# A one-core attention and expert kernel: first expert weights loaded ahead of the fills, the last batch's statistics ahead of the expert tiles, result loads spread

## The chip, the cores and the metric

The kernel runs on one core of a Trainium2 chip. The metric is the time of one execution on the device in microseconds (us); less is better. TensorE is called PE here, VectorE DVE, ScalarE ACT, GpSimd POOL. SyncE (SP) computes nothing in this kernel and only issues DMAs; POOL issues the indirect ones.

## The reference

Input x has 4 batches of 1024 tokens of 128 features, in float32. Two layers follow each other.

```python
# layer 1: attention with a sigmoid in place of the softmax
x1 = layernorm(x)
q, k, v = x1 @ Wq.T + bq, x1 @ Wk.T + bk, x1 @ Wv.T + bv
attn = sigmoid(layernorm(q) @ layernorm(k).T / sqrt(128) - log(1024))
x = x + layernorm(((attn @ v) @ Wo.T + bo) * layerscale)
# layer 2: 8 experts, the best 2 for each token, inner width 512
n = layernorm(x)
w = softmax(n @ gate_w.T + expert_bias)       # keep the 2 largest, scale them to sum 1
y = sum over the 2 chosen e of  w[e] * (gelu(n @ w_up[e].T) @ w_down[e].T)
x = x + layernorm(layernorm(y) + n)
```

## The kernel before

The program is one hand-written order. A list named `plan` is built once, and each engine walks it and emits its own part of every entry; so an engine does its work in the order of the list, and what it waits for is a semaphore.

**Front and attention.** A batch has 8 tiles of 128 tokens. After a short setup, `plan` runs over J = 0 to 31 (4 batches by 8 key tiles): `scores(J)` (L652 to L654), the sigmoid on ACT (L623) and `pv(J - 1)` (L750). Between them lie small steps of the next batch (`qkv` L693 on PE, L942 to L948 on DVE) and the turning of the 8 experts' weights: `wu` (L717, from `stage_up`) and `wd` (L721, from `stage_dn`). The first `wu` comes right behind `scores(0)`. `stage_up` and `stage_dn` have two buffers each; SP loads experts 0 and 1 at the start and each later one when the expert two before it is turned (L372 to L376). Ahead of them SP issues the small weights, the four batches of x (L361, L367), and then, at L371, two fills that write 2,535 KB each: the row for "no token" into every row of the sorted buffers `xs[0]` and `xs[1]` in HBM. Only the scatter below needs them.

**Routing.** The tokens fall into two halves of 16 tiles. For each half the steps `nT` (turn the normalised tokens, L709), `lg` (logits, L713), `rt` (counts, L725) and nine pieces of DVE work (`CHOOSE` and `SLOTS`) give every token two slots. POOL then scatters the half's token records with 32 indirect DMAs (L488) into `xs[h]`, which sorts them by expert.

**Expert tiles.** Each half has FT = 39 tiles of 128 sorted rows, 78 in all. For tile t PE does `up(t)` (8 matmuls, L766), turns the input of tile t + 2 (L757) and does `down(t - 1)` (8 matmuls, L775). ACT does the gelu (L587) and a copy of the turned input (L590). DVE copies the result of tile t - 1 out of PSUM into one of OUTS = 28 `yo` buffers (L1061), and `down(t)` waits for the copy of t - 2. POOL scatters each `yo` to HBM with one indirect DMA (L495). SP has one loop over t: it waits until `up(t)` is done, copies the expert's weights for tile t + 4 into one of 4 `w_tile` buffers (L427, 256 KB within SBUF) and loads the sorted input `xin` of tile t + 5 (L400, 64 KB). Before the first load of a half it waits for all 32 scatters of that half. With each half's fourth input it also loads `goes_to` (L404), 39 KB in pieces of 8 bytes.

**The last batch beside the tiles.** Attention of the last batch ends when most of the first half's scatter is done. Its residual and statistics are cut into ten pieces `last_0` to `last_9`: 0 to 7 are DVE work (line range L839 to L904), 8 and 9 the normalisation on ACT (L577). `work` puts piece n behind expert tile n, then `nT` behind tile 10, `lg` 11, `rt` 13 and the routing of half 1 behind 11 to 19. POOL has the turn for the second scatter in front of `scatter_y(0, 15)` (`ROUTED_AT - 1`).

**Results.** Each half's results come back in four parts of 512 KB (`load_results`, L388). Those of half 0 are loaded all four in the loop of SP at t = BESIDE - 3 = 53, and their final arithmetic (`pieces`: mix L1087, square L1104, and so on, 24 pieces) is spread by DVE over tiles 56 to 77. Half 1 is done after the last tile, as the tail.

Of the kernel before, what the change touches and what calls it, by code (L numbers as in the profile page):

```python
# [25 lines left out]
P = 128  # L26
# [20 lines left out]
def build_program(nc, x, Wq, bq, Wk, bk, Wv, bv, Wo, bo, layerscale, gate_w, expert_bias, w_up, w_down, out):  # L47
    B, S, D = x.shape
    E, I, _ = w_up.shape
# [3 lines left out]
    HALVES = 2  # L53
# [4 lines left out]
    FT = (HT * P * TOPK + E * (P - 1)) // P  # L58
# [6 lines left out]
    BESIDE = FT + 17  # L65
    ROUTED_AT = 16
# [12 lines left out]
    REC = D + 2  # L79
    xs = [nc.dram_tensor(f"sorted_x{h}", [FT * P, REC], F32, kind="Internal").ap() for h in range(HALVES)]  # L80
# [5 lines left out]
    with ExitStack() as ctx:  # L86
# [29 lines left out]
        no_token = sb("no_token", [P, 1, REC])  # L116
# [192 lines left out]
        work = {n: [("own", (name, B - 1), None)] for n, name in enumerate(LAST)}  # L309
        work[10] = [("step", NJ, ("nT", B - 1, 0)), ("step", NJ, ("nT", B - 1, 1))]  # L310
        work[11] = [("step", NJ, ("lg", B - 1, 0))]
        for n, name in enumerate(CHOOSE[:2] + SLOTS[:5] + CHOOSE[2:] + SLOTS[5:]):
            work.setdefault(11 + n, []).append(("own", (name, HALVES - 1), None))
        work[13].insert(0, ("step", NJ, ("rt", HALVES - 1, 0)))
        for i in range(STEPS):
# [4 lines left out]
        pieces = [("mix", 0), ("mix", 1), ("square", 0), ("mix", 2), ("square", 1), ("mix", 3), ("square", 2), ("square", 3), ("std a", 0),  # L320
                  ("std b", 0)]
# [32 lines left out]
        def _(sp):  # L354
# [11 lines left out]
            for b in range(1, B):  # L366
                sp.dma_start(X[:, b * BT:(b + 1) * BT, :], x_t[:, b * BT:(b + 1) * BT, :]).then_inc(x_loaded[b], 16)  # L367

            sp.wait_ge(consts, 4)
            for h in range(HALVES):  # L370
                sp.dma_start(xs[h].rearrange("(r p) d -> p r d", p=P), no_token[:, :, :].to_broadcast([P, FT, REC])).then_inc(cleared, 16)  # L371
            for e in range(E):  # L372
                if e >= 2:
                    sp.wait_ge(step_done, number[("wd", e - 2, 0)] + 1)
                sp.dma_start(stage_up[:, e % 2, :, :], w_up[e].rearrange("(c p) h -> p c h", p=P)).then_inc(up_loaded[e % 2], 16)
                sp.dma_start(stage_dn[:, e % 2, :], w_down[e]).then_inc(dn_loaded[e % 2], 16)  # L376

# [55 lines left out]
            for t in range(STEPS + 1):  # L433
# [4 lines left out]
                if t == BESIDE - 3:  # L438
                    for q in range(PARTS // 2):
                        load_results(q)  # L440
# [762 lines left out]
```

## Time and profile before

| | us |
|---|---|
| median of 3 runs | 440.59 (440.24 to 442.02) |
| the profiled execution | 437.8 |
| its span | 436.1 |

| engine | busy us | share of the span |
|---|---|---|
| PE | 338.6 | 78% |
| DVE | 212.4 | 49% |
| ACT | 177.7 | 41% |
| POOL | 145.4 | 33% |

The median is 2.8 us above the profiled execution. The kernel goes through stages with different limits: setup, attention until about 212 us, a wait for the first scatter until 224, the expert tiles until 398, and the tail. The share of an engine over the whole span says little; each stage has to be read for what ends last in it.

### The profile page before, as it was taken

To read this page: it belongs to the slowest core of one execution; us is meant where nothing else is said; L and a number is where in the kernel's file an instruction comes from. 1 tells how busy PE (TensorE), PEld (TensorE's weight loads), DVE (VectorE), ACT (ScalarE), POOL (GpSimd) and SP (SyncE) were. 2 spreads that over 40 slices of the span, in tenths; PEclk is the share of its full clock that TensorE was granted. 3 is DMA by queue.
4 is the path that set the end of the run, shared out by engine and by line. 5 is a ranking of instruction groups with operands and counts; after the bars stand their busy time and mean duration, and the time that the engine had idled before them with its cause. 6 is when DMAs were issued, how large, how long until landed. Compare 5 with 4: busy or idle time off the path is not lost.

```text
span 436.1 us, 7304 instructions
## 1 busy us (share of the span) xinstructions
PE 338.6 (78%) x2057; PEld 272.3 (62%) x2057; DVE 212.4 (49%) x1012; ACT 177.7 (41%) x403; POOL 145.4 (33%) x174
## 2 busy tenths in 40 slices
PE   5752999989898979999349999998789949994000
PEld 4341566546565547665239999998789949994000
DVE  3671655468257954764406376111011135763693
ACT  3652164416731661736314725433134404432350
POOL 3000000000000000377724436777777764554021
PEclk9965899999989996999759999999899969998555
DMA  5999101010101001014146546674766785654511
GB/s 154 247 201 189 45 6 50 0 48 2 48 0 48 2 0 48 21 50 151 53 55 203 191 140 220 198 228 160 169 231 221 251 282 186 214 185 140 179 48 48
DMA packets 66517, 53.54 MB, mean 123 GB/s; under 512 B 16328, under 2 KB 53200, under 8 KB 66480
## 3 DMA queue, kind: packets, MB, share of 16 engines
q1 hardware_dynamic: 61936, 43.70, 36.2%
q0 software_dynamic: 4544, 9.38, 6.7%
q8 instruction: 19, 0.31, 0.3%
q14 instruction: 18, 0.15, 0.1%
HBM read 15.95 MB, written 16.66 MB: 75 GB/s over the span
## 4 chain that ended last, share of the span: by engine, by line
PE 40%; DVE 15%; POOL 14%; DMA 11%; issue 7%; ACT 6%; SPq 5%; DVEq 0%; POOLq 0%
POOL sorted_x L488 14%; PE psS L766 11%; PE psO L775 11%; PE psO L750 6%; DMA stage_up<-in_L_ffn_w_up_dram 5%; DMA xin<-sorted_x 4%; SPq L371 3%; DVE QK L942 2%; PE psS L757 2%; PE psW L713 2%; ACT QK L570 2%; PE psW L693 2%; PE psW L721 1%; PE psS L654 1%; PE psS L652 1%
## 5 line engine op out<-in xcount | busy, mean ns | idle before, releaser
L488 POOL DMA_INDIRECT sorted_x<-rec,slots x64 | 61.5, 961 | 196.1 <-DVEq L1031 177.2
L495 POOL DMA_INDIRECT results<-yo,rows x78 | 76.3, 978 | 60.9 <-DVE yo L1061 39.3
L775 PE MATMUL psO<-wdn,probs 128*128 x624 | 85.2, 281 | 1.6 <-ACT probs L587 1.4
L766 PE MATMUL psS<-xe,w_tile 128*128 128x128 f32 x624 | 86.1, 283 | 0.1
L587 ACT ACTIVATE probs<-psS 128x512 f32<-128x512 f32 x78 | 46.6, 597 | 94.2 <-PE psS L766 94.2
L775 PEld LDWEIGHTS psO<-wdn,probs 128*128 128x128 f32 x624 | 78.0, 196 | 3.1 <-issue 3.1
L766 PEld LDWEIGHTS psS<-xe,w_tile 128*128 128x128 f32 x624 | 79.3, 199 | 0.3 <-issue 0.3
L1061 DVE COPY yo<-psO 128x128 f32<-128x128 f32 x78 | 22.7, 291 | 107.8 <-PE psO L775 92.3
L623 ACT ACTIVATE probs<-psS,neg_log_s,r_k 128x1024 f32<-128x1024 f32 x32 | 38.5, 1202 | 63.3 <-PE psS L654 63.3
L750 PE MATMUL psO<-probs,V 128*128 128x512 f32 x128 | 62.2, 611 | 0.0
L757 PE MATMUL psS<-ident,xin 128*128 128x128 f32 x78 | 22.4, 289 | 22.2 <-DMA xin<-sorted_x 22.2
L652 PE MATMUL psS<-qT_hi,kT_hi 128*128 128x512 f32 x64 | 38.0, 593 | 0.0
L750 PEld LDWEIGHTS psO<-probs,V 128*128 128x128 f32 x128 | 23.4, 199 | 18.0 <-issue 16.6
L693 PE MATMUL psW<-w_qkv,xT 128*128 128x384 f32 x64 | 27.7, 541 | 4.8 <-DVE V L944 2.7
L590 ACT ACTIVATE xe<-psS 128x128 f32<-128x128 f32 x78 | 21.2, 272 | 23.6 <-PE psS L757 23.5
L942 DVE SCALAR_TENSOR_TENSOR QK<-psW,r_nx,b_row 128x256 f32<-128x256 f32 x32 | 15.5, 484 | 30.7 <-PE psW L693 29.9
L757 PEld LDWEIGHTS psS<-ident,xin 128*128 128x128 f32 x78 | 11.6, 149 | 23.2 <-issue 12.0
L654 PE MATMUL psS<-qT_hi,kT_lo 128*128 128x512 f32 x64 | 25.7, 401 | 0.0
L653 PE MATMUL psS<-qT_lo,kT_hi 128*128 128x512 f32 x64 | 25.5, 399 | 0.0
L693 PEld LDWEIGHTS psW<-w_qkv,xT 128*128 128x128 f32 x64 | 11.0, 201 | 18.5 <-DVE V L944 10.4
L652 PEld LDWEIGHTS psS<-qT_hi,kT_hi 128*128 128x128 f32 x64 | 12.4, 193 | 8.8 <-issue 6.9
L653 PEld LDWEIGHTS psS<-qT_lo,kT_hi 128*128 128x128 f32 x64 | 12.4, 193 | 8.6 <-issue 6.7
(192 smaller groups left out, 407.6 us busy)
## 6 DMA issues: line engine op xcount, KB each, us to landing
w_tile<-wup SPq DMA_DIRECT2D x78, 256.0 KB
sorted_x<-no_token SPq DMA_DIRECT2D x2, 2535.0 KB, 24.4
xin<-sorted_x SPq DMA_DIRECT2D x78, 64.0 KB
X<-in_L_attn_x_dram SPq DMA_DIRECT2D x4, 512.0 KB, 4.8
stage_up<-in_L_ffn_w_up_dram SPq DMA_DIRECT2D x8, 256.0 KB, 2.6
stage_dn<-in_L_ffn_w_down_dram SPq DMA_DIRECT2D x8, 256.0 KB, 2.9
QK<-results SPq DMA_DIRECT2D x4, 512.0 KB, 4.6
V<-results SPq DMA_DIRECT2D x4, 512.0 KB, 7.0
```

What stands on the lines that cost most here:

```text
L488: pool.indirect_dma_start(xs[h][:, :], bass.IndirectOffsetOnAxis(ap=slots[:, h, c, t:t + 1], axis=0), rec[:, h * HT + t, :], None).then_in ...
L495: pool.indirect_dma_start(zs_dram[h][:, :], bass.IndirectOffsetOnAxis(ap=rows[:, h, i:i + 1], axis=0), yo[:, t % OUTS, :], None).then_inc( ...
L587: act.activation(hT[:, t % 2, :], psU[:, t % 2, :], ACT.Gelu).then_inc(hT_ready, 1)
L623: act.activation(probs[:, J % 2, :], psS[:, J % 2, :], ACT.Sigmoid, bias=neg_log_s[:, 0:1], scale=r_k[:, b % 2, j:j + 1]).then_inc(probs_r ...
L652: pe.matmul(dst, lhs[0], rhs[0], start=True, stop=False)
L653: pe.matmul(dst, lhs[0], rhs[1], start=False, stop=False)
L654: return pe.matmul(dst, lhs[1], rhs[0], start=False, stop=True)
L693: ins = pe.matmul(W[:, 0:3 * P], xT[:, g * P:(g + 1) * P], w_qkv[:, :], start=True, stop=True)
L750: ins = pe.matmul(psO[:, cols], V[:, b % 2, j, :], probs[:, J % 2, cols], start=(j == 0), stop=(j == BT - 1))
L757: pe.transpose(psX[:, t % 2, :], xin[:, t % XINS, :], ident[:, :]).then_inc(xT_done, 1)
L766: ins = pe.matmul(psU[:, t % 2, part], w_tile[:, t % RING, part], xe[:, t % 2, :], start=True, stop=True)
L775: ins = pe.matmul(psY[:, t % 2, :], hT[:, t % 2, c * P:(c + 1) * P], w, start=(c == 0), stop=(c == IC - 1))
```

## The change

Three orders change; no instruction is added or taken away.

1. SP's order at the start: batch 1, the weights of experts 0 and 1, batches 2 and 3, and then the fills. Experts 2 to 7 follow as before.
2. `last_0` to `last_7` (all on DVE) come before the first expert tile; `last_8` and `last_9` (ACT) behind tiles 0 and 1, `nT` behind 2, `lg` 3, `rt` 5, and the nine routing pieces of half 1 behind 3 to 10. POOL's second scatter has its turn in front of `scatter_y(0, 6)`.
3. The four result loads of half 0 are issued at SP's loops 54, 56, 58 and 60, one each. `BESIDE` is 57, so the 24 pieces lie on tiles 57 to 77, and mix and square alternate part by part.

```diff
--- before.py
+++ after.py
@@ -62,8 +62,8 @@
     STEPS = TILES + 1
     XINS = 8
     OUTS = 28
-    BESIDE = FT + 17
-    ROUTED_AT = 16
+    BESIDE = FT + 18
+    ROUTED_AT = 7
     ROWS_AT = 1
     PACK = 7
     RING = 4
@@ -306,19 +306,19 @@
 
         plan += [("step", NJ, s) for s in (("pj", B - 1, 0), ("pj", B - 1, 1))]
         LAST = tuple(f"last_{n}" for n in range(10))
-        work = {n: [("own", (name, B - 1), None)] for n, name in enumerate(LAST)}
-        work[10] = [("step", NJ, ("nT", B - 1, 0)), ("step", NJ, ("nT", B - 1, 1))]
-        work[11] = [("step", NJ, ("lg", B - 1, 0))]
-        for n, name in enumerate(CHOOSE[:2] + SLOTS[:5] + CHOOSE[2:] + SLOTS[5:]):
-            work.setdefault(11 + n, []).append(("own", (name, HALVES - 1), None))
-        work[13].insert(0, ("step", NJ, ("rt", HALVES - 1, 0)))
+        plan += [("own", (name, B - 1), None) for name in LAST[:-2]]
+        work = {0: [("own", (LAST[-2], B - 1), None)], 1: [("own", (LAST[-1], B - 1), None)]}
+        work[2] = [("step", NJ, ("nT", B - 1, 0)), ("step", NJ, ("nT", B - 1, 1))]
+        work[3] = [("step", NJ, ("lg", B - 1, 0))]
+        work[5] = [("step", NJ, ("rt", HALVES - 1, 0))]
+        for name, i in zip(CHOOSE[:2] + SLOTS[:5] + CHOOSE[2:] + SLOTS[5:], (3, 4, 5, 6, 6, 7, 8, 9, 10)):
+            work.setdefault(i, []).append(("own", (name, HALVES - 1), None))
         for i in range(STEPS):
             plan.append(("expert", i, None))
             plan += work.get(i, [])
 
 
-        pieces = [("mix", 0), ("mix", 1), ("square", 0), ("mix", 2), ("square", 1), ("mix", 3), ("square", 2), ("square", 3), ("std a", 0),
-                  ("std b", 0)]
+        pieces = [(kind, q) for q in range(TAIL) for kind in ("mix", "square")] + [("std a", 0), ("std b", 0)]
         pieces += [(kind, q) for q in range(TAIL) for kind in ("norm", "square2")]
         pieces += [("std2 a", 0), ("std2 b", 0)] + [("out", q) for q in range(TAIL)]
         final_beside = {}
@@ -363,17 +363,25 @@
                 load_column(i, r).then_inc(row_loaded, 16)
             sp.dma_start(eb_row[:, :], expert_bias.rearrange("(a d) -> a d", a=1).to_broadcast([P, E])).then_inc(row_loaded, 16)
             sp.dma_start(gate_nat[:, :], gate_w).then_inc(gate_loaded, 16)
-            for b in range(1, B):
+            def load_batch(b):
                 sp.dma_start(X[:, b * BT:(b + 1) * BT, :], x_t[:, b * BT:(b + 1) * BT, :]).then_inc(x_loaded[b], 16)
 
-            sp.wait_ge(consts, 4)
-            for h in range(HALVES):
-                sp.dma_start(xs[h].rearrange("(r p) d -> p r d", p=P), no_token[:, :, :].to_broadcast([P, FT, REC])).then_inc(cleared, 16)
-            for e in range(E):
+            def load_expert(e):
                 if e >= 2:
                     sp.wait_ge(step_done, number[("wd", e - 2, 0)] + 1)
                 sp.dma_start(stage_up[:, e % 2, :, :], w_up[e].rearrange("(c p) h -> p c h", p=P)).then_inc(up_loaded[e % 2], 16)
                 sp.dma_start(stage_dn[:, e % 2, :], w_down[e]).then_inc(dn_loaded[e % 2], 16)
+
+            load_batch(1)
+            for e in range(2):
+                load_expert(e)
+            for b in range(2, B):
+                load_batch(b)
+            sp.wait_ge(consts, 4)
+            for h in range(HALVES):
+                sp.dma_start(xs[h].rearrange("(r p) d -> p r d", p=P), no_token[:, :, :].to_broadcast([P, FT, REC])).then_inc(cleared, 16)
+            for e in range(2, E):
+                load_expert(e)
 
             def load_results(q):
 
@@ -435,9 +443,8 @@
                     copy_weights(t + RING)
                 if t + XLEAD < TILES:
                     load(t + XLEAD)
-                if t == BESIDE - 3:
-                    for q in range(PARTS // 2):
-                        load_results(q)
+                if t - BESIDE + 3 in range(0, 2 * TAIL, 2):
+                    load_results((t - BESIDE + 3) // 2)
                 for kind, q in final_beside.get(t - 1, []):
                     if kind == "out":
                         store_final(q)
```

## Rows read from the trace of the kernel before

**Rows 1.** The page: busy tenths of PE in 40 slices of 10.9 us.
```profile
PE   5752999989898979999349999998789949994000
```

**Rows 2.** Chain of waits in order of time (start, length, what), the first 70 us.
```profile
20.85 20.87 DMA stage_up<-in_L_ffn_w_up_dram
```

**Rows 3.** Timeline of PE: start, us, instruction, idle before it and its releaser.
```profile
41.85 1.09 PE L717 MATMUL psW<-ident,stage_up 128*128 128x128 f32 x4 [7.68 <-DMA stage_up<-in_L_ffn_w_up_dram]
```

**Rows 4.** Windows: length, busy us (count) of five engines; granted clock, DMA share, GB/s.
```profile
30.00:34.00 4.00, 4.00 (x14) 3.06 (x12) 3.59 (x26) 2.68 (x4) 0.00 (x0) 0.50 1.23 223
...
41.80:46.40 4.60, 4.55 (x11) 2.76 (x12) 2.00 (x8) 0.60 (x1) 0.00 (x0) 0.56 0.21 69
...
320.00:344.00 24.00, 24.00 (x218) 24.00 (x217) 3.78 (x13) 9.18 (x24) 18.19 (x19) 1.00 0.70 229
...
349.50:355.50 6.00, 0.34 (x4) 0.15 (x2) 1.93 (x7) 0.60 (x1) 4.64 (x5) 0.79 0.99 339
```

**Rows 5.** Timeline of DVE: batch 2's statistics from first to last; 3: last_0's end, first tile copy.
```profile
191.51 0.17 DVE L830 TENSOR_SCALAR newton_v<-ss 128x8 f32<-128x8 f32 x1
...
201.22 0.22 DVE L859 SCALAR_TENSOR_TENSOR r_nx<-mv,r_nx 128x8 f32<-128x8 f32 x1
...
216.91 0.17 DVE L841 SCALAR_TENSOR_TENSOR r_qkp<-newton_t,r_qkp 128x8 f32<-128x8 f32 x1
230.88 0.29 DVE L1061 COPY yo<-psO 128x128 f32<-128x128 f32 x1 [13.81 <-PE psO L775]
```

**Rows 6.** Timeline of POOL: scatters of the halves 0 (four of them) and 1 (first, last).
```profile
191.14 0.96 POOL L488 DMA_INDIRECT sorted_x<-rec,slots  x1 [0.30 <-issue]
...
201.25 0.96 POOL L488 DMA_INDIRECT sorted_x<-rec,slots  x1 [0.30 <-issue]
...
211.34 0.96 POOL L488 DMA_INDIRECT sorted_x<-rec,slots  x1 [0.30 <-issue]
...
220.18 0.96 POOL L488 DMA_INDIRECT sorted_x<-rec,slots  x1 [0.30 <-issue]
...
264.64 0.96 POOL L488 DMA_INDIRECT sorted_x<-rec,slots  x1 [1.17 <-DVEq L1031]
...
303.78 0.95 POOL L488 DMA_INDIRECT sorted_x<-rec,slots  x1 [0.30 <-issue]
```

**Rows 7.** Timeline of ACT: the first of its two normalising pieces.
```profile
243.91 1.65 ACT L577 ACTIVATE rec<-X,r_nx 128x128 f32<-128x128 f32 x4
```

**Rows 8.** Timeline of DVE: result copies of tiles 34, 39, 40, 55, 57 and 77.
```profile
300.83 0.29 DVE L1061 COPY yo<-psO 128x128 f32<-128x128 f32 x1 [1.60 <-PE psO L775]
...
316.84 0.29 DVE L1061 COPY yo<-psO 128x128 f32<-128x128 f32 x1 [1.60 <-PE psO L775]
...
320.50 0.29 DVE L1061 COPY yo<-psO 128x128 f32<-128x128 f32 x1 [2.55 <-PE psO L775]
...
348.93 0.29 DVE L1061 COPY yo<-psO 128x128 f32<-128x128 f32 x1 [1.60 <-PE psO L775]
...
360.89 0.29 DVE L1061 COPY yo<-psO 128x128 f32<-128x128 f32 x1 [1.72 <-issue]
...
397.89 0.28 DVE L1061 COPY yo<-psO 128x128 f32<-128x128 f32 x1
```

**Rows 9.** Chain of waits, 296 to 365 us.
```profile
303.78 2.38 DMA sorted_x<-rec,slots
...
315.10 3.76 DMA xin<-sorted_x
...
347.40 8.00 DMA xin<-sorted_x
```

**Rows 10.** Timeline of SP (start, us of issue): w_tile of tile 38; two result loads.
```profile
298.16 0.49 SPq L427 DMA_DIRECT2D w_tile<-wup  x1
...
344.52 0.92 SPq L388 DMA_DIRECT2D QK<-results  x2
```

**Rows 11.** Line L388, the eight result loads: issue to landing.
```profile
DMA to landing us min/median/max: 3.9/5.6/8.2
```

## The prediction, made before the changed kernel was seen

> **What bounds the kernel now.** I read the busy slices of the page first: PE is at nine tenths nearly everywhere, so what can be won lies in its holes [rows 1]. There are four: the fourth slice (33 to 44 us), slices 20 and 21 (212 to 224), one or two tenths near 305 and 350, and the tail. For each hole I then read the chain of waits for what ended last, the timeline of PE for its length, and the timelines of SP, POOL and DVE for what stood in front of that. Where a hole lies inside the expert tiles I measure its price on the copies of the results, one a tile: undisturbed tiles are (348.93 - 320.50) / 15 = 1.895 us apart [rows 8], so whatever a pair of copies has above that is the price, the lower clock after the hole included.
>
> All terms are made against the profiled execution (437.8 us, span 436.1). The median stands 2.8 us above it; I take the same distance for the changed kernel. Times below are those of the trace before, so that a saving in front shifts everything behind it.
>
> **Part 1, weights ahead of the fills.** PE is ready for the first `wu` when its last scores end and stands 7.7 us for `stage_up` [rows 3]. The chain shows why: that load is issued at 20.85 us and lands 20.87 us later, behind the fills [rows 2]. Put ahead of them it is issued near 7 us with at most 1.5 MB in front of it and around it; the windows show 223 GB/s while the fills run [rows 4], so 1.5 MB are some 7 us: it lands by 16 us, 18 us before it is needed. So the whole 7.7 us goes. What is late next is nothing on SP: the fills are needed by the first scatter, eight steps of 1.26 us ahead of 191.14, that is at 181 us [rows 6], experts 2 and later wait for PE and not for a queue, batches 2 and 3 are needed after 70 us. DVE's statistics of batch 1 end just as the wait begins, and its first work behind it needs the matmuls of PE. Those run at half clock at present: 0.50 ahead of the hole and 0.56 behind it, for 4.6 us [rows 4]. Without the hole PE works on from about 30 us; between no gain and half of the 2.3 us that full clock would save (DVE's copies limit the rest), I take 0.5. **Part 1: -8.2 us (-7.7 to -8.9).** It is an engine-bound chain from there to the second layer, so the saving should reach the first scatter undiminished.
>
> **Part 2, the last batch's statistics and the routing.** Moved to the front of the tiles are DVE's `last_0` to `last_7`. Batch 2 did the same work in one piece, 191.51 to 201.44 = 9.9 us; `last_0` is done there already at 217.1 [rows 5], so about 8.5 us follow and end at 225.6. DVE is idle until its first result copy at 230.88 [rows 5]: cover 13.8 us, cost nothing. If the first scatter ended 5 us sooner the cover would be gone; nothing here moves it against this work. On ACT the two normalising pieces of 1.65 us [rows 7] come beside tiles 0 and 1, when PE runs slowly after its hole and ACT is mostly idle; they cost 0 to 0.5 us, I take 0. `nT`, `lg` and `rt` cost PE the same at tiles 2, 3 and 5 as at 10, 11 and 13. On DVE two pieces share tile 6; the copy behind them comes at most about 2 us late and has 2.8 us before a `down` needs it (two tiles less the 1 us of a `down`): 0, at worst 0.5.
>
> What it gives is the time of the second scatter. It starts at 264.64 and its last one is issued at 303.78 [rows 6], landed 2.4 us later [rows 9]; 31 steps of 1.263 us. SP wants it at 298.7, right behind the weight copy for tile 38 [rows 10]. Eight tiles sooner is 8 x 1.895 = 15.2 us, and the slots now share a tile with the places, up to 1.9 more: I take 16. It then lands at 290, 8.5 us before SP asks. Tiles 34 to 39 lost 316.84 - 300.83 - 5 x 1.895 = 6.5 us by it [rows 8]; they go in full. The next tile lost another 1.8 us (316.84 to 320.50) on an input that took 3.76 us behind `goes_to` [rows 9]. That load is issued in the same loop as before, so its loss may stay whole; but four inputs and three weight copies were crowded in front of it, so it may vanish. I take 0.8 of it back. **Part 2: -7.3 us (-6.0 to -8.3).**
>
> POOL's queue is what this moves past. Results 6 to 38 now wait behind the second scatter instead of 15 to 38. With 28 buffers the copy of tile 34 needs result 6, out at 248.6 + 32 x 1.263 + 4 = 293 against 300.8: 8 us of room. From the scatter's start POOL has 32 + 72 = 104 instructions at 1.263 = 131 us without a rest, so it could end at 380 and PE's last tile at about 383.5: POOL is 3 to 4 us from being the bound.
>
> **Part 3, result loads apart.** The four loads are issued together at 344.52 [rows 10]; the next inputs queue behind 2 MB, one takes 8.00 us [rows 9], DMA is 0.99 busy at 339 GB/s and PE does 0.34 us of work in 6 [rows 4]. Copies 55 to 57 stand 11.96 us apart instead of 3.79: 8.2 us lost [rows 8]. One load of 512 KB at that rate is 1.5 us of all DMA engines. The steady tiles use 0.70 of them [rows 4], so two tiles (3.8 us) have 1.1 us free: a load is nearly digested before the next, the backlog stays under 2.5 us. An input is issued about 1.2 us after `up(t)` (two issues of some 0.5 us each, [rows 10]) and is needed three tiles, 5.7 us, after it, so it may take 4.5 us. Its own part is an estimate: 8.00 less 2 MB at 339 GB/s (6.2 us) is 1.8 us, 2.5 with a weight copy ahead of it; with 1.5 of backlog it takes about 4. The first one is up to 1 us worse off, since SP first walks through 28 waits. I leave 0.7 us of stall (0 to 3). DVE: a mix follows the result copy that comes two and a half tiles (4.8 us) after `up(t)`, and its load is issued 1.7 us after `up(t)`: with the copy's 0.3 that is 3.4 us from issue to mix (5.3 for the first), and loads land after 3.9 to 8.2 us, all of them four at a time [rows 11]. So DVE will wait 0.5 to 2 us for three of them; a `down` feels it only when the mix (1.2) and the next copy (0.3) end later than 9.6 us after `up(t)`, from 9.6 - 1.7 - 1.5 = 6.4 us of landing on. Cost 0 here, 5 us if all took 8.2. The pieces squeezed from 22 into 21 tiles give at most 3 us in a tile once, inside the same slack. **Part 3: -7.5 us (-3 to -8.2).**
>
> **Sum.** 437.8 - 8.2 - 7.3 - 7.5 = 414.8 for the profiled execution, 440.6 - 23.0 = **417.6 us** for the median. The tail is untouched.
>
> **The rivals.**
> *A: the spread loads still hold up the inputs.* For it: the queue is SP's own and an input stands behind whatever is issued first, and at 0.70 share there is little room. Against it: a quarter of the load at a time. If half of the 8.2 us stays, 421.
> *B: POOL becomes the bound.* For it: 104 instructions in a row and only 3 to 4 us of room. It decides from the moment the second scatter starts later than about 252; each us beyond costs one. With routing done at 254 to 256, 420 to 422.
> *C: the front's saving shrinks,* because PE then meets another wait (DVE's 1.3 us a tile in the first `qkv` steps, or a weight load squeezed by the fills). If half is lost, 421.5.
> *D: DVE's work holds up POOL.* POOL would stand still while DVE computes beside the last scatters of half 0, from 217.1 to 221.1: up to 4.1 us later tiles, 421.7. The rows speak against it: eight scatters took 10.11 us with DVE busy (191.14 to 201.25) and eight took 10.09 with it idle (to 211.34) [rows 6]. The Trainium skill, page SBUF - State Buffer, section "Who interferes with whom", says that VectorE and GpSimd share one port pair as an exclusive lock and that descriptors written by GpSimd can starve behind VectorE; by that rule the change would pay this price, and by the trace it does not.
> *E: slower than before.* One mechanism: DVE waits for each spread load in front of a result copy, so PE stops at tiles 58, 60 and 62. It costs 3 x (L - 6.4) us for a landing time L and begins at 6.4; to eat the 23 us and 2.2 more, L must be 14.8. The longest seen is 8.2 [rows 11]. At such a landing, 443.
> *F: nothing is won.* Each hole is closed and another opens of the same length: 440.
>
> **How the numbers follow.** The forecast of 417.6 with its own range 415 to 420 gets 0.60; A 0.15, B 0.10, C 0.08, D 0.03, E 0.02, F 0.02. The floor is all holes closed in full with the best clock: 8.9 + 8.3 + 8.2 = 25.4, 415.2, and 1.5 us less for the spread of the runs: 413.7. Upward the range takes in A to D singly and a small loss beside it: 423.5. About what a measurement of this kernel can tell from no change is 0.5%, 2.2 us. Faster by more: 0.96; within it 0.02; slower 0.02.
>
> **What would show it.** Part 1: PE's idle time ahead of the first `stage_up` matmul is under 0.5 us and the ninth scatter starts near 183 (191.14 before). Part 2: `last_7` ends before the first result copy, the second scatter starts 16 us sooner relative to the first tile, and the copies 34 to 39 stand 1.9 us apart; left is a hole of about 1 us at tile 40. Part 3: inputs beside the result loads take 3 to 5 us and no PE hole over 1 us stands between tiles 54 and 64. B is shown by DVE or SP waiting for POOL's results near the end, A by idle PE behind `xin`. The prediction is wrong if the second scatter starts less than 8 us sooner, if a spread load takes over 7 us, or if a wait of PE that the trace before does not show appears between 30 and 180 us.

## The result and the profile after

| | before | changed | |
|---|---|---|---|
| median of four runs each, one chip, us | 441.30 (440.24 to 442.52) | 419.00 (416.72 to 420.31) | ratio 0.9496, interval 0.9453 to 0.9539 |
| profiled execution, us | 437.8 | 420.31 | -17.5 |
| its span, us | 436.1 | 418.6 | -17.5 |
| same two kernels, a second chip | 437.21 | 417.72 | 0.9525, 0.9489 to 0.9562 |
| and a third | 438.27 | 418.70 | 0.9562, 0.9536 to 0.9587 |

The ratios leave out an execution over 1.5% above the fastest of its kernel; that is one here, 420.96 us on the second chip.

The forecast of 417.6 (413.7 to 423.5) stands 1.4 us under the median of 419.0. The medians and the profiled executions must be read apart, though. Between the medians lie 22.3 us, between the two profiled executions only 17.5: that of before was 3.5 us under its median, that of the changed kernel 1.3 us over. The terms of the prediction add up to 23.0 and are to be held against 17.5.

The page of the changed kernel, busy tenths of PE and granted clock in 40 slices of 10.5 us (against [rows 1]):

```profile
span 418.6 us, 7296 instructions
...
PE   4759999899898969999419999999989989993000
...
PEclk9968999999789986999858999999999999998555
```

The hole of the fourth slice is gone, the step from the layers to the tiles (slices 20 and 21) stands, and the 7 and the 4 near the end have become 8 and 8, one slice each. Next, what PE does where it stood 7.68 us [rows 3]: timeline of PE (start, us, instruction).

```profile
33.47 0.63 PE L661 MATMUL psS<-qT_hi,kT_lo 128*128 128x512 f32 x1
33.90 1.06 PE L724 MATMUL psW<-ident,stage_up 128*128 128x128 f32 x4
34.75 2.92 PE L700 MATMUL psW<-w_qkv,xT 128*128 128x384 f32 x6
```

The first `stage_up` matmul begins as the last scores end, with no idle time. The first `pv` step of batch 0 behind it, on PE's timeline of the changed kernel:

```profile
43.05 1.88 PE L757 MATMUL psO<-probs,V 128*128 128x512 f32 x4
```

and of the kernel before:

```profile
51.61 1.88 PE L750 MATMUL psO<-probs,V 128*128 128x512 f32 x4
```

The result copies answer to [rows 5, 8]; timeline of DVE, the end of `last_7` and the copies of tiles 0, 34, 39, 40, 55, 57, 58, 60, 66 and 77 (in the brackets DVE's idle time before, and what ended it):

```profile
218.76 0.17 DVE L866 SCALAR_TENSOR_TENSOR r_nx<-mv,r_nx 128x8 f32<-128x8 f32 x1
223.92 0.29 DVE L1068 COPY yo<-psO 128x128 f32<-128x128 f32 x1 [5.00 <-PE psO L782]
...
293.71 0.29 DVE L1068 COPY yo<-psO 128x128 f32<-128x128 f32 x1 [1.60 <-PE psO L782]
...
303.19 0.29 DVE L1068 COPY yo<-psO 128x128 f32<-128x128 f32 x1 [1.60 <-issue]
...
307.25 0.29 DVE L1068 COPY yo<-psO 128x128 f32<-128x128 f32 x1 [2.95 <-PE psO L782]
...
336.64 0.29 DVE L1068 COPY yo<-psO 128x128 f32<-128x128 f32 x1 [1.60 <-PE psO L782]
...
340.90 0.29 DVE L1068 COPY yo<-psO 128x128 f32<-128x128 f32 x1
...
344.41 0.29 DVE L1068 COPY yo<-psO 128x128 f32<-128x128 f32 x1
...
349.62 0.29 DVE L1068 COPY yo<-psO 128x128 f32<-128x128 f32 x1
...
360.43 0.29 DVE L1068 COPY yo<-psO 128x128 f32<-128x128 f32 x1 [0.47 <-DVE f_ss L1111]
...
380.37 0.28 DVE L1068 COPY yo<-psO 128x128 f32<-128x128 f32 x1
```

Subtracting them from the copies of before makes the account of the whole change. What is won up to a place is the difference there:

| place | before | changed | won so far |
|---|---|---|---|
| first `pv` step of batch 0 | 51.61 | 43.05 | 8.56 |
| copy of tile 0 | 230.88 | 223.92 | 6.96 |
| tile 34 | 300.83 | 293.71 | 7.12 |
| tile 39 | 316.84 | 303.19 | 13.65 |
| tile 40 | 320.50 | 307.25 | 13.25 |
| tile 55 | 348.93 | 336.64 | 12.29 |
| tile 57 | 360.89 | 340.90 | 19.99 |
| tile 77 | 397.89 | 380.37 | 17.52 |

So part 1 brings 7.0 us, part 2 6.3 (up to tile 40), part 3 4.3 (from tile 40 to the end, with a loss of 0.96 at tile 53 in it that is not the loads', see below). The account rests on one profile of the kernel before, and its front varies too: in the profiles of parts 2 and 3 alone, whose order up to the end of attention is unchanged, the copy of tile 0 stands at 231.12 and 232.79, up to 1.9 us later than the 230.88 used here. Tiles 34 to 39 are 9.48 us apart = 5 x 1.895: that hole is closed entirely. The tail behind tile 77 takes 38.2 us as before. Time was given back at four places: at 110 us, at tile 40 (304 us), at tile 53 and from tile 57 on.

**At 110 us.** One step of the gate's logits for batch 0 costs more. Timeline of PE, changed kernel:

```profile
110.20 3.36 PE L720 MATMUL psW<-gate_T,xn2T 128*128 128x8 f32 x16 [1.43 <-ACT xn2T L561]
```

and the same step of the kernel before:

```profile
118.79 1.92 PE L713 MATMUL psW<-gate_T,xn2T 128*128 128x8 f32 x16 [1.43 <-ACT xn2T L554]
```

The wait ahead is the same; the sixteen small matmuls take 1.75 times as long. The windows around them (length, busy us and count of PE, PEld, DVE, ACT and POOL, granted clock, DMA share, GB/s) show a clock of 0.70 against 0.82:

```profile
108.00:114.00 6.00, 4.42 (x23) 4.25 (x24) 0.37 (x2) 2.06 (x4) 0.00 (x0) 0.70 0.00 0
```

```profile
117.00:123.00 6.00, 4.58 (x30) 3.80 (x29) 2.18 (x14) 2.84 (x5) 0.00 (x0) 0.82 0.00 0
```

More of the stretch ran at the lower of the two levels, 1.2 GHz instead of 2.4. The lead is 8.6 us at this step (118.79 - 110.20) and 6.9 at the next batch's (164.87 - 157.95): the step itself lost 1.4 us, and 1.7 are missing in every step behind it. A slow logits step isn't new: that of batch 1 takes 3.55 us in every profile of this case, the kernel before included.

**From 295 to 366 us.** The chain of waits (start, length, what) names two of the others, the `w_tile` issue with the input behind it, and the inputs beside the result loads (against [rows 9]):

```profile
298.64 2.59 SPq L435
301.28 4.34 DMA xin<-sorted_x
...
338.00 1.42 SPq L396
343.59 5.64 DMA xin<-sorted_x
```

PE stands for two of these inputs, and DVE for three of the loads (2.05, 2.13 and 0.61 us), of which the first is shown; timeline of PE:

```profile
344.29 0.33 PE L764 MATMUL psS<-ident,xin 128*128 128x128 f32 x1 [0.99 <-DMA xin<-sorted_x]
...
349.27 0.33 PE L764 MATMUL psS<-ident,xin 128*128 128x128 f32 x1 [0.51 <-DMA xin<-sorted_x]
```

and of DVE:

```profile
343.24 1.14 DVE L1094 SCALAR_TENSOR_TENSOR QK<-QK,gates 128x128 f32<-128x128 f32 x4 [2.05 <-DMA QK<-results]
```

The third is the 0.96 us at tile 53, where PE stands 0.69 us; timelines of PE and SP:

```profile
331.65 1.15 PE L782 MATMUL psO<-wdn,probs 128*128 x8 [0.69 <-issue]
...
333.54 0.37 SPq L396 DMA_DIRECT2D QK<-results  x1
```

That is ahead of the first result load, so the spread loads don't cause it. What PE waited for the profile doesn't show.

Behind it, the longest DMA on the chain is 5.64 instead of 8.00 us, and the window over the four loads shows PE at 14.2 of 16 us with the DMA engines 0.96 busy:

```profile
338.00:354.00 16.00, 14.24 (x120) 13.38 (x119) 9.84 (x54) 5.42 (x15) 12.09 (x13) 1.00 0.96 308
```

The eight result loads now land after these times (line L396, against [rows 11]):

```profile
DMA to landing us min/median/max: 3.6/5.6/7.0
```

The four spread ones by themselves (the same line, 333 to 347 us):

```profile
DMA to landing us min/median/max: 3.6/5.7/6.2
```

Last, POOL's timeline: the first scatter of half 0, the 31st and the last (the 32nd) beside DVE's work, the first and the last of half 1 (against [rows 6]), and one wait late in the tiles.

```profile
173.81 1.19 POOL L495 DMA_INDIRECT sorted_x<-rec,slots  x1 [169.02 <-DVEq L1038]
...
211.92 1.11 POOL L495 DMA_INDIRECT sorted_x<-rec,slots  x1 [0.30 <-issue]
213.34 0.96 POOL L495 DMA_INDIRECT sorted_x<-rec,slots  x1 [0.30 <-issue]
...
241.81 0.96 POOL L495 DMA_INDIRECT sorted_x<-rec,slots  x1 [2.31 <-DVEq L1038]
...
280.97 0.96 POOL L495 DMA_INDIRECT sorted_x<-rec,slots  x1 [0.30 <-issue]
...
353.59 0.96 POOL L502 DMA_INDIRECT results<-yo,rows  x1 [0.56 <-DVE yo L1068]
```

The second scatter begins 17.9 us behind the first tile's copy (241.81 - 223.92), before it was 33.8 (264.64 - 230.88): 15.9 us sooner. At 353.59 POOL waits for DVE again, so it has caught up and isn't the bound.

### The profile page after: what moved, and what is told of

It reads as the page before. It is cut to its first block, busy times and chain, and to the rows that moved or that the text cites. A ratio compares the mean times of both kernels' runs of the same rounds, so it can differ in the third digit from the quotient of the medians.

```text
span 418.6 us, 7296 instructions
## 1 busy us (share of the span) xinstructions
PE 335.2 (80%) x2057; PEld 269.9 (64%) x2057; DVE 213.9 (51%) x1012; ACT 177.4 (42%) x403; POOL 145.3 (35%) x174
## 4 chain that ended last, share of the span: by engine, by line
PE 52%; DVE 18%; POOL 7%; ACT 7%; issue 6%; DMA 5%; SPq 2%; DVEq 0%; POOLq 0%
PE psS L773 15%; PE psO L782 14%; POOL sorted_x L495 7%; PE psO L757 6%; DMA xin<-sorted_x 3%; DVE QK L949 3%; PE psW L720 2%; PE psS L764 2%; PE psW L700 2%; ACT QK L577 2%; DVE V L951 2%; PE psS L661 2%; PE psS L659 2%; PE psS L660 2%; PE psW L694 2%
## 5 line engine op out<-in xcount | busy, mean ns | idle before, releaser
L782 PE MATMUL psO<-wdn,probs 128*128 x624 | 83.4, 277 | 1.9 <-ACT probs L594 0.8
L773 PE MATMUL psS<-xe,w_tile 128*128 128x128 f32 x624 | 84.3, 279 | 0.2 <-ACT xe L597 0.2
L782 PEld LDWEIGHTS psO<-wdn,probs 128*128 128x128 f32 x624 | 76.1, 192 | 3.3 <-issue 3.1
L773 PEld LDWEIGHTS psS<-xe,w_tile 128*128 128x128 f32 x624 | 77.6, 196 | 0.4 <-issue 0.4
L764 PE MATMUL psS<-ident,xin 128*128 128x128 f32 x78 | 21.9, 283 | 15.2 <-DMA xin<-sorted_x 15.2
L700 PEld LDWEIGHTS psW<-w_qkv,xT 128*128 128x128 f32 x64 | 10.5, 193 | 18.5 <-DVE V L951 10.3
```

The costliest lines, as they stand in the source:

```text
L700: ins = pe.matmul(W[:, 0:3 * P], xT[:, g * P:(g + 1) * P], w_qkv[:, :], start=True, stop=True)
L764: pe.transpose(psX[:, t % 2, :], xin[:, t % XINS, :], ident[:, :]).then_inc(xT_done, 1)
L773: ins = pe.matmul(psU[:, t % 2, part], w_tile[:, t % RING, part], xe[:, t % 2, :], start=True, stop=True)
L782: ins = pe.matmul(psY[:, t % 2, :], hT[:, t % 2, c * P:(c + 1) * P], w, start=(c == 0), stop=(c == IC - 1))
```

## The experiments

The questions: does each part bring alone what the account gives it, or do they hang together; what costs the 2.2 us at tile 40; how much room does the second scatter have; and what holds up the inputs beside the result loads, how close they stand, how large each is, or the bytes themselves. The parts alone and the changed kernel beside them ran together on one chip (kernel before: 437.21 us). `goes_to` in four, the loads three tiles apart, the eight small loads and the routing eight tiles later ran on another (438.33), the other four on a third (438.27).

**Part 1 alone**, the kernel before with

```diff
-            for b in range(1, B):
+            load_batch(1)
+            for e in range(2):
+                load_expert(e)
+            for b in range(2, B):
+                load_batch(b)
             ... the fills ...
-            for e in range(E):
+            for e in range(2, E):
```

> The kernel before with part 1 alone (weights of experts 0 and 1 ahead of the fills). Theory of the prediction: 8.2 us less than before, all of it still there at the first scatter. Rival, read from the trace of the changed kernel: 8.6 us are won at the first pv, and in some executions 1.6 us are given back where the logits step of batch 0 or 1 runs at half clock; then the median lies 7 to 8.6 us below before and two groups of times some 1.5 us apart appear.

Measured: 429.75 us, ratio 0.9818 (0.9788 to 0.9848), span 426.6. The first copy comes at 221.55, 9.33 us sooner. Here the logits step has no such loss, on PE's timeline:

```profile
109.82 2.13 PE L721 MATMUL psW<-gate_T,xn2T 128*128 128x8 f32 x16 [1.42 <-ACT xn2T L562]
```

Over all profiles with part 1 the first copy comes 8.5 to 9.4 us sooner where this step keeps its clock (four profiles) and 6.4 to 8.3 where it doesn't (seven); more varies in the front than this step's 1.4 us. By the ratio part 1 is 8.0 us of 437.21. The five executions, 428.37 to 430.33 us, don't fall into two groups, but the profiled one is the shortest and has a mean granted clock of 0.903 where the other four have 0.895: it may be the exception in which the step was fast.

**Part 2 alone**:

```diff
-    ROUTED_AT = 16
+    ROUTED_AT = 7
...
-        work = {n: [("own", (name, B - 1), None)] for n, name in enumerate(LAST)}
-        work[10] = [("step", NJ, ("nT", B - 1, 0)), ("step", NJ, ("nT", B - 1, 1))]
+        plan += [("own", (name, B - 1), None) for name in LAST[:-2]]
+        work = {0: [("own", (LAST[-2], B - 1), None)], 1: [("own", (LAST[-1], B - 1), None)]}
+        work[2] = [("step", NJ, ("nT", B - 1, 0)), ("step", NJ, ("nT", B - 1, 1))]
...
```

> The kernel before with part 2 alone (statistics in front of the tiles, routing beside tiles 3 to 6, POOL's second scatter in front of result 6). Theory of the prediction: 7.3 us less, 0.8 of it from the tile behind goes_to. Reading of the changed kernel's trace: 6.3 us less, since the tile behind goes_to still loses 2.2 us. Rival: POOL becomes the bound or the four result loads together cost more than before; then 4 us less or under.

Measured: 431.47 us, ratio 0.9843 (0.9811 to 0.9875). Copies of tiles 34 and 39 on DVE's timeline:

```profile
300.83 0.29 DVE L1062 COPY yo<-psO 128x128 f32<-128x128 f32 x1 [1.60 <-PE psO L776]
...
310.31 0.29 DVE L1062 COPY yo<-psO 128x128 f32<-128x128 f32 x1 [1.60 <-PE psO L776]
```

Tile 34 stands where it stood before to the hundredth, tile 39 comes 6.53 us sooner (316.84 before). The hole is closed without parts 1 and 3, and the 0.8 us hoped for at tile 40 aren't there: 6.4 us are won at tile 40. At tile 77 it is 5.7. Here too 0.96 us go at tile 53, ahead of the result loads, which this kernel still issues together, at 338.70; PE's timeline:

```profile
338.49 1.15 PE L776 MATMUL psO<-wdn,probs 128*128 x8 [0.69 <-ACT probs L588]
```

So that loss comes without parts 1 and 3.

**Part 3 alone**:

```diff
-    BESIDE = FT + 17
+    BESIDE = FT + 18
...
-                if t == BESIDE - 3:
-                    for q in range(PARTS // 2):
-                        load_results(q)
+                if t - BESIDE + 3 in range(0, 2 * TAIL, 2):
+                    load_results((t - BESIDE + 3) // 2)
```

> The kernel before with part 3 alone (result loads two tiles apart). Theory of the prediction: 7.5 us less. Reading of the changed kernel's trace: 4.3 us less, 3.9 us of stall being left between tiles 52 and 64. If the remaining stall comes from part 2 (POOL scatters without a rest beside the loads), it is nearer 7; if it comes from the loads themselves, 4 to 5.

Measured: 433.25 us, ratio 0.9887 (0.9856 to 0.9918). It starts the tiles 1.9 us late in its profile and is then 1.42 behind at tile 55, 6.30 ahead at tile 57 and 4.10 ahead at the end: 5.5 us, and 2.2 more were won at tile 57 and lost again behind it. The loss behind tile 57 is part 3's own and not a sign of parts 1 and 2. Nothing is lost at tile 53 here. The edit moves the pieces one tile on as well as the loads; the two were not tried apart.

**The changed kernel beside them.**

> The changed kernel once more, for a second profile and times beside the parts alone. If the parts simply add, its gain is the sum of the three. Its profile tells whether the half clock at the logits step of batch 1 (1.6 us) and the 0.7 us of idle PE at tile 53 belong to the kernel or to that one execution: if to the kernel, they stand in this profile too.

Measured: 417.72 us, ratio 0.9525 (0.9489 to 0.9562). The parts alone save 8.0, 6.9 and 4.9 us by their ratios, together 19.8; the whole saves 20.8. Within the intervals they add. The profiled execution of this run was the longest of its six, 420.96 us against 414.63 to 418.75, and the account is not drawn from it: by it the parts bring 7.3, 6.6 and 2.7 us, and PE stands 1.61 us for one input beside the loads. What was asked of it: the slow logits step is there (3.46 us; the expectation calls it batch 1's, it is the one at 110 us), and so is a loss at tile 53 (0.73 us).

**`goes_to` in four pieces**, one a tile, instead of one load:

```diff
...
-                    sp.dma_start(goes_to[:, :, :], xs[h].rearrange("(r p) d -> p r d", p=P)[:, :, D:D + 2]).then_inc(goes_loaded, 16)
+                if i in (0, 1, 2, 3) if h > 0 else i == 3:
+                    lo, hi = (i * 10, min(FT, i * 10 + 10)) if h > 0 else (0, FT)
+                    sp.dma_start(goes_to[:, lo:hi, :], xs[h].rearrange("(r p) d -> p r d", p=P)[:, lo:hi, D:D + 2]).then_inc(goes_loaded, 16)
...
```

> The changed kernel, with half 1's goes_to loaded in four pieces (10 tiles each, the last 9) behind the inputs of tiles 39 to 42, where it was one load of 39 KB behind that of tile 42. In the changed kernel the copies of tiles 39 and 40 stand 4.06 us apart, 2.2 us lost. If the 4992 pieces of 8 bytes hold the queue in one block of some 3 us, four blocks of 0.8 us hide in the lead of the inputs and the loss goes: about 2 us faster. If any load that follows such pieces is late, the 2.2 us are only spread over four tiles and nothing is won.

Measured: 417.60 us, ratio 0.9538 (0.9503 to 0.9574), span 416.0. Tiles 39 and 40 on DVE's timeline:

```profile
303.37 0.29 DVE L1069 COPY yo<-psO 128x128 f32<-128x128 f32 x1 [1.60 <-PE psO L783]
305.26 0.29 DVE L1069 COPY yo<-psO 128x128 f32<-128x128 f32 x1 [0.80 <-DVE rows L1079]
```

1.89 us apart, in the changed kernel 4.06. From tile 34 to 40 it is 11.74 us, 0.37 over six undisturbed tiles, against 13.54 in the changed kernel, 2.17 over: the stall is that one load's, and 1.8 of it go. On SP each quarter is issued in 0.45 us and the `w_tile` behind it in 0.49 to 0.65, where it took 2.59 behind the whole one. By the ratios, 0.9538 against the changed kernel's 0.9525 and 0.9562, it can't be told apart from it.

**Result loads three tiles apart** instead of two:

```diff
-                if t - BESIDE + 3 in range(0, 2 * TAIL, 2):
-                    load_results((t - BESIDE + 3) // 2)
+                if t - BESIDE + 6 in range(0, 3 * TAIL, 3):
+                    load_results((t - BESIDE + 6) // 3)
```

> The changed kernel, with the four result loads at SP's loops 51, 54, 57 and 60 instead of 54, 56, 58 and 60. In the changed kernel the copies of tiles 56 to 66 lose 2.5 us against an undisturbed pace. Average share: steady tiles take 0.70 of the DMA engines and a load every two tiles adds 0.4, over the whole; every three tiles it adds 0.26, under it, so the loss falls below 0.7 us (about 2 us faster). Rival, the burst of one 512 KB load delays the next input whatever the distance: the loss stays at 2 us or more.

Measured: 419.34 us, ratio 0.9566 (0.9539 to 0.9593), span 415.7. From tile 52 to 66 the copies are 29.73 us apart; undisturbed it would be 14 x 1.895 = 26.53. So 3.2 us are lost, in the changed kernel 3.9 (30.43). The losses stand elsewhere now, 1.36 at tiles 53 and 54, 0.46 at 57 and 1.38 at 60, and hardly shrank: the first load is issued at 325.69, so it is ahead of tile 53 here. The 0.46 at tile 57 is in every profile (0.44 to 0.48 in all whose loads are spread). More room between the loads does not cure it.

**Eight loads of 256 KB**, one a tile, in place of four of 512 KB:

```diff
+                a = slice(2 * part, 2 * part + 2)
+                sp.dma_start(two[q % 4][:, a, :, :], src[:, a, :, :]).then_inc(z_loaded[q], 16)
...
-                if t - BESIDE + 3 in range(0, 2 * TAIL, 2):
-                    load_results((t - BESIDE + 3) // 2)
+                if t - BESIDE + 4 in range(2 * TAIL):
+                    load_results(*divmod(t - BESIDE + 4, 2))
...
```

> The changed kernel, with each result load cut in two loads of 256 KB, one behind each of SP's loops 53 to 60. The average rate of the result loads is that of the changed kernel, the burst is half. If the average decides (0.70 + 0.4 of the DMA engines), the loss of 2.5 us stays; if the burst decides, it goes below 1 us.

Measured: 417.99 us, ratio 0.9542 (0.9517 to 0.9566), span 417.1. Tiles 52 to 66 take 31.80 us, 5.3 over the undisturbed: smaller bursts are no better, in the trace worse.

**A quarter of the bytes.** The result loads of half 0 fetch one of four slices each, so three quarters of what the final additions of that half need is left out; the number of loads, their tiles and DVE's work stay.

```diff
-                sp.dma_start(two[q % 4], src).then_inc(z_loaded[q], 16)
+                n = FP if q >= 4 else 1
+                sp.dma_start(two[q % 4][:, 0:n, :, :], src[:, 0:n, :, :]).then_inc(z_loaded[q], 16)
```

> The changed kernel, with each of the four spread result loads cut to a quarter of its bytes (128 KB, the first of its four tiles; the rest of half 0's results is not loaded and its output is not the kernel's). The number of DMAs, their place in SP's order, SP's waits and DVE's work stay. If the bytes on the DMA engines cause the stall beside the loads, the 2.5 us that the copies of tiles 56 to 66 lose fall below 0.5. If SP's extra issues and its walk through 28 waits cause it, or DVE's pieces, more than 1.5 us stay.

Measured, one execution: 417.32 us, span 415.6. The same window as above:

```profile
338.00:354.00 16.00, 15.93 (x139) 15.48 (x139) 11.56 (x65) 6.12 (x16) 12.34 (x13) 1.00 0.73 235
```

PE works 15.93 of 16 us and stands for no input, the DMA share falls from 0.96 to 0.73, and tiles 57 to 66 take 17.48 us (undisturbed 17.06, changed kernel 19.53). From tile 52 to 66 1.1 us are lost instead of 3.9, or 3.7 in the changed kernel's profile on the same chip; of the 1.1, 0.2 are at tile 53 and 0.45 at 57. Over tiles 56 to 66, as the expectation words it, 0.9 us are lost and not under 0.5; its 2.5 us of the changed kernel are those of tiles 57 to 66, where 0.4 are left. Of what was varied here, spacing, size of a piece and bytes, the bytes alone took the stall away. A quarter of the bytes is also a quarter of the rows moved, and those two were not told apart; DVE, too, gets its data sooner.

**Routing eight tiles later**, with the statistics left in front:

```diff
-        work = {0: [("own", (LAST[-2], B - 1), None)], 1: [("own", (LAST[-1], B - 1), None)]}
-        work[2] = [("step", NJ, ("nT", B - 1, 0)), ("step", NJ, ("nT", B - 1, 1))]
+        SHIFT = 8
+        work = {SHIFT: [("own", (LAST[-2], B - 1), None)], SHIFT + 1: [("own", (LAST[-1], B - 1), None)]}
+        work[SHIFT + 2] = [("step", NJ, ("nT", B - 1, 0)), ("step", NJ, ("nT", B - 1, 1))]
...
```

> The changed kernel, with the statistics still in front of the tiles, but last_8, last_9, nT, lg, rt and the routing of half 1 eight tiles later (behind 8 to 18) and POOL's second scatter in front of result 14. If only the time of the second scatter counts, the hole near tile 36 comes back (6.5 us between the copies 34 and 39) and the 6 us of part 2 are lost nearly whole. If the statistics in PE's idle time were worth something by themselves, more than 1 us of part 2 stays.

Measured, one execution: 424.25 us, span 422.5. Tiles 34, 38 and 39 on DVE's timeline:

```profile
292.42 0.29 DVE L1069 COPY yo<-psO 128x128 f32<-128x128 f32 x1 [1.60 <-PE psO L783]
...
306.10 0.29 DVE L1069 COPY yo<-psO 128x128 f32<-128x128 f32 x1 [1.60 <-PE psO L783]
308.00 0.29 DVE L1069 COPY yo<-psO 128x128 f32<-128x128 f32 x1 [1.60 <-PE psO L783]
```

15.58 us for five tiles: 6.1 lost. POOL's turn for the second scatter moved by eight tiles too (`ROUTED_AT` 15). The hole depends on where the routing stands, not on the statistics.

**Routing four tiles later**, the same with `SHIFT = 4`:

> The changed kernel, with last_8 to the end of the routing of half 1 four tiles later and POOL's second scatter in front of result 10. The prediction gives the second scatter 8.5 us of room before SP asks for it; four tiles are 7.6 us. So no hole between the copies of tiles 34 and 39 (9.5 us apart, within 0.3), and the span is that of the changed kernel. If the room is smaller than reckoned, as it would be with POOL held up by DVE's work, a hole of the missing length stands there.

Measured, one execution: 419.66 us, span 417.9. Tiles 34 and 39:

```profile
294.16 0.29 DVE L1069 COPY yo<-psO 128x128 f32<-128x128 f32 x1 [1.61 <-issue]
...
304.02 0.29 DVE L1069 COPY yo<-psO 128x128 f32<-128x128 f32 x1 [1.60 <-PE psO L783]
```

9.86 us, 0.38 over the undisturbed. The last scatter on POOL's timeline and SP's issue of the first input that needs it:

```profile
289.06 0.96 POOL L496 DMA_INDIRECT sorted_x<-rec,slots  x1 [0.30 <-issue]
292.09 1.45 SPq L409 DMA_DIRECT2D xin<-sorted_x  x1
```

If it lands in 2.4 us as in the kernel before [rows 9], the scatter was done at 291.4, and SP's weight copy ahead of the input ended at 292.0: 0.5 us of the room were left, where the prediction's 8.5 less 7.6 gives 0.9. SP didn't wait, so the 0.38 us are not the scatter's; the kernel with `goes_to` in four loses 0.37 over the same tiles with the routing where it was. Their cause is open.

**`goes_to` in four and uneven loads**, what the runs before point to: the quarters of `goes_to` from above, and the result loads behind loops 53, 55, 58 and 60.

```diff
-                if t - BESIDE + 3 in range(0, 2 * TAIL, 2):
-                    load_results((t - BESIDE + 3) // 2)
+                if t - BESIDE in (-4, -2, 1, 3):
+                    load_results((-4, -2, 1, 3).index(t - BESIDE))
```

> The changed kernel with goes_to in four pieces and the result loads at SP's loops 53, 55, 58 and 60. The two stalls that it is to shorten cost 2.2 us at tile 40 and 3.9 us from tile 52 to 66 in the changed kernel. Expected: the first gone, the second at 2.5 to 3.5 us; 2.5 to 3.5 us faster than the changed kernel beside it. If uneven spacing does nothing, 2 us faster.

Measured: 417.09 us (415.61 to 417.47), ratio 0.9517 (0.9490 to 0.9544), span 415.6.

**The changed kernel beside it:**

> The changed kernel once more on the same chip as the version above, as its measure. Expected 19 to 22 us below the kernel before. Its profile is the third of this kernel: if the 0.7 us of idle PE at tile 53 is the kernel's own, it stands there again; the half clock at the logits step of batch 0 may or may not.

Measured: 418.70 us (418.11 to 419.48), ratio 0.9562 (0.9536 to 0.9587), span 417.4. The version with both is 1.6 us below it, 0.4%, and the intervals overlap: it isn't shown to be better. Nor do the two profiles ascribe the lead to the edit. Tile 77 comes 1.68 us sooner there (377.64 against 379.32), but 1.48 of it stand at tile 0 already (222.10 against 223.58), ahead of everything that was edited. From tile 34 to 40 it wins 0.63 (12.41 against 13.04 us), and from 52 to 66 it loses 0.44 (30.65 against 30.21): the uneven loads bring nothing. In this second profile of the changed kernel the account reads 7.3, 6.8 and 4.5 us for the parts. The logits step ran slowly again:

```profile
109.98 3.42 PE L720 MATMUL psW<-gate_T,xn2T 128*128 128x8 f32 x16 [1.42 <-ACT xn2T L561]
```

but the loss at tile 53 was 0.2 us instead of 0.96. Over the eleven profiles with part 2 it lay between 0 and 1.0 us, and in the three without part 2 (before, parts 1 and 3 alone) it was nothing. That part 2 brings it is likely by this count, but not shown, and its mechanism is open.

## Why the prediction held, and where it did not

| part | forecast | first and last profile of the changed kernel | alone, by ratio |
|---|---|---|---|
| 1 | 8.2 (7.7 to 8.9) | 7.0 and 7.3 | 8.0 |
| 2 | 7.3 (6.0 to 8.3) | 6.3 and 6.8 | 6.9 |
| 3 | 7.5 (3 to 8.2) | 4.3 and 4.5 | 4.9 |
| sum | 23.0 | 17.5 and 18.6 | 19.8 |

**Part 1.** The steps hold: the weights are there when PE asks, the 7.7 us go whole, and a little over that comes back at the faster clock behind it, 8.6 us at the first `pv` step against 8.2 forecast. "The saving should reach the first scatter undiminished" is the sentence that failed: 7.0 arrive, and the loss begins where the logits step fell to the lower clock. It varies: of the profiles with part 1, all three of the changed kernel and those of `goes_to` in four, the quarter of the bytes and both later routings show this loss; those of part 1 alone, the loads three tiles apart, the eight small loads and the uneven loads do not. In the three profiles without part 1 this step takes 1.92 us, but in two of them, parts 2 and 3 alone, it is batch 2's that is slow (3.55 and 3.23 us, 1.92 in the kernel before). So no part of the change is needed for such a step to fall. Only the clock's level is shown, not what tips it.

**Part 2.** The second scatter came 15.9 us sooner (forecast 16), `last_7` ended 5.0 us ahead of the first copy (forecast 5.3), the hole of 6.5 us went to the hundredth, and moving the routing back by four and eight tiles found the room and the hole within 0.6 us of the working (0.5 of 0.9 us left, and 6.1 lost for 15.2 - 8.5 = 6.7). The term that was mis-sized is the next one, "I take 0.8 of it back": at tile 40 2.2 us are lost instead of 1.8 (1.7 in the second profile, 1.9 with part 2 alone), where 1.0 was forecast. The crowd of inputs in front of `goes_to` was not what that stall lived on; it is mostly the one load's, as its split shows. The prediction also has no term for the loss at tile 53.

**Part 3.** This is the step that failed: "a load is nearly digested before the next, the backlog stays under 2.5 us", and from it "I leave 0.7 us of stall". Left were 8.2 - 4.3 = 3.9 and 8.2 - 4.5 = 3.7 us. Of these, 0.96 and 0.19 stand at tile 53 ahead of the first load, so beside the loads 2.9 and 3.5 us were left where 0.7 was forecast. The prediction's own rows speak against its sentence. The steady tiles move 229 GB/s and the engines full 339 [rows 4]; 512 KB every 3.79 us are 138 GB/s more, 367 in all. What the working called nearly digested leaves 0.4 us each time by its own numbers, 1.5 needed and 1.1 free, and it counted on the stream of tiles as even. The busy tenths of the DMA engines from 320 to 344 us of the kernel before, in slices of 0.6 us, show bursts:

```profile
DMA  9794099697099399078769349433959953874977
```

The run with a quarter of the bytes shows that it is the load on the DMA engines. Three tiles' spacing, where 0.3 x 5.69 = 1.7 us would be free for 1.5, cost 3.2 us all the same (2.7 without tile 53): the average share alone does not tell when an input is late, and what sets it below a full load stays open. The range of this term, down to 3, did take it in.

**Why the median hit all the same.** The sum was 5.5 us too large against the like profile (414.8 forecast, 420.3 measured) and 1.4 too small against the median. The difference is the distance between median and profiled execution, which the prediction took as 2.8 us and the same for both: it was 3.5 before and -1.3 after. On the other two chips the kernel before ran at 437.2 and 438.3 us, and there the change saves 19.5 us, not 22.3. Some 3 us of the agreement are thus luck of one chip's runs.

**The rivals.** *A* came about: 3.7 and 3.9 of the 8.2 us stayed, about the half that it named, with inputs of 5.6 us on the chain; it described part 3 better than the forecast did. *B* did not come: the second scatter began at 241.8, and POOL waits for DVE at the end. *C*, half the saving lost to another wait, did not come: the lead stays at 8.6 us up to the step at 110 us, and what it loses there is the clock's. *D* did not come: 31 steps of the first scatter took 39.53 us (173.81 to 213.34), before 39.37 (180.81 to 220.18), with DVE busy beside the last of them in both; one of them was 0.15 us longer. The rule of the Trainium skill quoted there, page SBUF - State Buffer, section "Who interferes with whom", was priced at up to 4.1 us by taking all of DVE's work as holding the lock; the same section ties the lock to some forms of DVE instruction only, those in a 2-port mode and those with two SBUF inputs beside a GpSimd instruction that reads SBUF. In this trace it is 0.16 us at most. *E* did not come: DVE waited 2.13 us at the longest for a load and no wait of PE there is put down to DVE; the spread loads landed in 6.2 us at the longest where 14.8 were needed. *F* did not come.

**The signs named in advance.** The ninth scatter starts at 184.2 (forecast 183), PE's idle time ahead of `stage_up` is nothing, the statistics, the second scatter and the copies of tiles 34 to 39 stand as said. The hole at tile 40 is 2.2 us instead of 1, and an input beside the loads takes 5.6 instead of 3 to 5. The longest hole of PE there, 0.99 us, is at its bound of 1, and in one other profile of this kernel it is 1.61.

## What to carry to other kernels

Check a transfer that is spread over a steady stream as a sum of rates first: where stream and transfer together exceeded what the full engines were seen to move (367 against 339 GB/s), spreading saved the pile-up at one place and kept a stall at several pieces. Staying just under that sum is no cure either: three tiles apart it is 229 + 92 = 321 GB/s, and 2.7 to 3.2 us were lost. Make the account of a change on a clock inside the kernel, here the copy of each tile, and hold a sum of terms against the profile that it was made on; median and profiled execution differed here by 3.5 us one way and 1.3 the other. A hole with one late load behind it (first weights, second scatter) was priced to within 0.4 us from its rows here, a shared resource near its limit was 2.2 to 2.8 us off.

## What the runs showed of the hardware that was not expected

A load in 4992 pieces of 8 bytes (`goes_to`) is followed by a slow queue, though its own issue takes 0.46 us: the next issue on SP takes 2.59 us instead of 0.5, and an input behind it lands after 4.34 us. In four parts, one a tile, they leave 0.37 us of the 2.17 lost between tiles 34 and 40 (1.04 in the other kernel that splits it). The same sixteen matmuls of 128 x 8 took 1.92, 2.13, 3.36 and 3.42 us in four profiles (before, part 1 alone, the changed kernel twice) with the same wait of 1.42 to 1.43 us ahead of them. The 6 us around the two slow ones have a granted clock of 0.70 and 0.68, those around the other two 0.82 and 0.78. Nothing in the work of the step had been changed, and 1.4 us hang on it.
